# A decoder layer with routed experts: a new order of the first stage's steps, the table of sure blocks in seven parts, and two blocks inside the last steps

### What does this kernel compute?

```python
def reference(x, ctx, ...):
    # attention: q = x@Wqa@Wqb, kv = x@Wkva@Wkvb, rope, causal softmax, @Wout + bout
    x = layernorm(x + attn(x))
    # cross attention: allowed keys are j == i, or min(i, j) % 32 == 0
    x = layernorm(x + xattn(x, ctx, ctx))
    # experts: one of 4 by argmax of the gate
    idx = argmax(softmax(x @ Wg + bg))
    h = gelu(einsum('bld,edf->belf', x, W1) + b1)       # 128 -> 512
    y = einsum('belf,efd->beld', h, W2) + b2            # 512 -> 128
    x = layernorm(x + y[idx])
    return x
```

### What does the change do?

All four engines' steps get a new order of operations, and some operations move by a step (the copy of `qT` on ScalarE from step t to t+1, the reading of `ps3` for `rden` and `att` from t-4 to t-3, the rank of four tiles from t-11 to t-12, the routed store from t-14 to t-15), so that there are 79 steps instead of 78. PSUM banks are dealt out anew, and twelve rings of two buffers become rings of four, the diagonal `b2_d` shares a later buffer. The table of sure blocks, one chain of dependent operations at step 64, becomes seven parts, one at the start of each of the steps 64 to 70; a part waits for the part before. `all_steps` runs the second stage's block steps 0 and 1 after the steps 72 and 75; the waits that stood between the stages on TensorE move into block steps 0 and 2, and the table of the last blocks follows block step 1 instead of 0. No operation of the tiles or blocks is added or taken out, and TensorE's products stay as they are.

```diff
-SKEW = 14
+SKEW = 15
...
+BLOCKS_IN = (72, 75)
...
-        rc, rs, qk = (ring(n, 2, [P, QKW]) for n in ("rc", "rs", "qk"))
+        rc, rs, qk = (ring(n, 4, [P, QKW]) for n in ("rc", "rs", "qk"))
...
-        sm0, pr0, pr1 = (ring(n, 2, [P, H * SEQ // 2]) for n in ("sm0", "pr0", "pr1"))
-        o_s = ring("o_s", 2, [P, R * SEQ])
+        sm0, pr0, pr1 = (ring(n, 4, [P, H * SEQ // 2]) for n in ("sm0", "pr0", "pr1"))
+        o_s = ring("o_s", 4, [P, R * SEQ])
...
-        QK, PT, qTk = (ring(n, 2, [P, 2 * P]) for n in ("QK", "PT", "qTk"))
+        QK, PT, qTk = (ring(n, 4, [P, 2 * P]) for n in ("QK", "PT", "qTk"))
...
-        kx = ring("kx", 2, [P, 2 * G * SEQ])
-        pT = ring("pT", 2, [P, H * SEQ])
+        kx = ring("kx", 4, [P, 2 * G * SEQ])
+        pT = ring("pT", 4, [P, H * SEQ])
...
-        bA, bE, bC, bD = ps2, ps4, ps6, ps3
-        hid = [ps1, ps5, ps7, ps0]
+        bA, bC, bD = ps5, ps3, ps0
+        hid = [ps7, ps2, ps6, ps1]
...
+        def all_steps(eng, step, block_step, skew):
+            for t in range(TILES + SKEW):
+                step(t, t % UNROLL, t // UNROLL)
+                if t in BLOCKS_IN:
+                    block_step(BLOCKS_IN.index(t), BLOCKS_IN.index(t), 0)
+            for j in range(len(BLOCKS_IN), BLOCKS + skew):
+                block_step(j, j % UB, j // UB)
+
...
             def block_step(j, k, i):
+                if j == 0:
+                    after(pe, S.vc, TILES - 1)
+                    after(pe, S.q2c, TILES - 1)
+                    after(pe, S.pd, TILES - 1)
+                    after(pe, S.U, TILES - 1)
+                    after(pe, S.cxc, TILES - 1)
+                    after(pe, S.x2p, TILES - 1)
+                if j == 2:
+                    after(pe, S.LG, TILES - 1)
+                    after(pe, S.base, TILES // 4 - 1)
                 x_, h_, z_ = j, j - 1, j - 2
                 hw_ = wr[(k - 1) % 4]
                 hg = gl[(k - 1) % 2]
...
+            all_steps(pe, step, block_step, 1)
 
...
+            def note(ins):
+
+                count[0] += 1
+                ins.then_inc(S.sched_v, 1)
 
...
+            def sure_schedule(part):
+                dve.wait_ge(S.sched_v, count[0])
+                if part == 0:
+                    end = base[(SURE_TILES // 4 - 1) % 2][0:1, :]
+                    after(dve, S.base, SURE_TILES // 4 - 1)
+                    chain(tt(sure_i[:, 2, 0:EXPERTS], end, K.ebase[0:1, :], ALU.subtract))
+                    note(V.tensor_scalar(sure_i[:, 2, 0:EXPERTS], sure_i[:, 2, 0:EXPERTS], BLOCK.bit_length() - 1, None, ALU.arith_shift_right))
+                if part == 1:
+                    chain(V.tensor_copy(full, sure_i[:, 2, 0:EXPERTS]))
+                    note(tt(upto_, full.unsqueeze(1).broadcast_to([1, EXPERTS, EXPERTS]),
+                            K.upto[0:1, :].rearrange("p (a b) -> p a b", b=EXPERTS), ALU.mult))
+                if part == 2:
+                    chain(V.tensor_reduce(cum_, upto_, AX.X, ALU.add))
+                    tt(spread_, jb, cum_.unsqueeze(2).broadcast_to([1, EXPERTS, 32]), ALU.is_ge)
+                    V.memset(taken[:, EXPERTS:EXPERTS + 1], 0.0)
+                    V.tensor_scalar(low, cum_, float(SURE), None, ALU.min)
+                    note(V.tensor_scalar(full, full, -float(BLOCK), float(REGION), ALU.mult, ALU.add))
+                if part == 3:
+                    V.tensor_copy(taken[:, 0:1], low[:, 0:1])
+                    tt(taken[:, 1:EXPERTS], low[:, 1:], low[:, 0:EXPERTS - 1], ALU.subtract)
+                    note(V.tensor_reduce(sure_f[:, 7, :], spread_[:, 0:EXPERTS - 1].rearrange("p e j -> p j e"), AX.X, ALU.add))
+                if part == 4:
+                    V.tensor_copy(sure_i[:, 0, :], sure_f[:, 7, :]).then_inc(S.expert_done, 1)
+                    V.tensor_scalar(start_, t_[:, 0:1].broadcast_to([1, 32]), float(BLOCK), None, ALU.mult)
+                    note(tt(spread_, spread_, full.unsqueeze(2).broadcast_to([1, EXPERTS, 32]), ALU.mult))
+                if part == 5:
+                    tt(start_, start_, K.jrow[0:1, :], ALU.add)
+                    note(V.tensor_reduce(sure_f[:, 6, :], spread_.rearrange("p e j -> p j e"), AX.X, ALU.add))
+                if part == 6:
+                    tt(sure_i[:, 1, :], sure_f[:, 6, :], K.jrow[0:1, :], ALU.add).then_inc(S.sched_done, 1)
 
...
-                if t == SURE_AT:
-                    sure_schedule()
...
+                if 0 <= t - SURE_AT <= 6:
+                    sure_schedule(t - SURE_AT)
...
             def block_step_and_schedule(j, k, i):
                 block_step(j, k, i)
-                if j == 0:
+                if j == 1:
                     schedule()
 
-            block_steps(dve, block_step_and_schedule, 2)
+            all_steps(dve, step, block_step_and_schedule, 2)
 
 
```

More of the change, by code:

```diff
@@ L378, in setup @@
                     pe.wait_ge(S.setup_p, 6)
-                    mm(ps1[:], K.ones, b2_d[:], start=True, stop=True).then_inc(S.bv_ps, 1)
+                    mm(ps5[:], K.ones, b2_d[:], start=True, stop=True).then_inc(S.bv_ps, 1)
                 if t == 3:
@@ L400, in step @@
                     after_dma(pe, xT_loaded[s % 4], turn(i, s, 4))
-                    after_last(pe, (S.x1Tc, u - 6), (S.s5, u - 7), (S.vb, u - 1), (S.x1Tc, u - 7), (S.s5, u - 8), (S.vb, u - 2))
-                    mm(ps7[:, 0:QKW + G * DH], xT[s % 4][:], wqkv[:], start=True, stop=True).then_inc(S.qkv, 1)
+                    mm(ps1[:, 0:QKW + G * DH], xT[s % 4][:], wqkv[:], start=True, stop=True).then_inc(S.qkv, 1)
+                u, s = t - 8, k - 8
+                if live(u):
+                    after(pe, S.PTc, u)
+                    mm(ps6[:, 0:E], PT[s % 4][:, P:2 * P], V[s % 4][:], start=True, stop=True).then_inc(S.od, 1)
+                u, s = t - 12, k - 12
+                if live(u) and s % 4 == 3:
+                    after_last(pe, (S.x2Tc, u + 2), (S.oc, u + 8), (S.s5, u + 5), (S.attTc, u + 7), (S.x2Tc, u + 1), (S.oc, u + 7))
+                    after(pe, S.oh, i * 2 + s // 4)
+                    mm(ps4[:, 0:20], tri16[:], onehot[s // 4 % 2][:], start=True, stop=False)
+                    for n in range(4):
+                        m = mm(ps4[:, 4 * (n + 1):20], ones16[:], onehot[s // 4 % 2][:, 0:16 - 4 * n], start=False, stop=(n == 3))
+                    m.then_inc(S.rank, 1)
                 u, s = t - 10, k - 10
@@ L405, in step @@
                     after(pe, S.x2Tc, u)
[L406 to L410, removed]
+                    mm(ps0[:, 0:EXPERTS], x2T[s % 4][:], W.Wg, start=True, stop=True).then_inc(S.gate, 1)
                 u, s = t - 3, k - 3
                 if live(u):
-                    after_last(pe, (S.qTc, u + 2), (S.oc, u - 1), (S.pTc0, u - 1), (S.qTc, u + 1), (S.oc, u - 2), (S.pTc0, u - 2))
+                    after_last(pe, (S.vc, u - 3), (S.pTc1, u - 1), (S.vc, u - 4), (S.pTc1, u - 2))
                     for q in range(4):
[L415 to L425, removed]
+                        m = tr(ps5[:, q * P:(q + 1) * P], pr1[s % 4][:, q * P:(q + 1) * P], K.ident)
                     m.then_inc(S.pT1, 1)
@@ L442, in step @@
[L442 to L450, removed]
+                    after_last(pe, (S.LG, u - 9), (S.PTc, u - 7), (S.sub0, u - 1), (S.LG, u - 10), (S.PTc, u - 8), (S.sub0, u - 2))
@@ L451, in step @@
+                    mm(ps0[:, 0:G * SEQ], ident16[:], mask16[:], start=True, stop=False).then_inc(S.mk0, 1)
+                u, s = t - 4, k - 4
+                if live(u):
+                    after(pe, S.base, i * 2 + (s - 7) // 4 - 1)
+                    after(pe, S.attn, u)
+                    tr(ps4[:, 0:P], att[s % 4][:], K.ident).then_inc(S.attT, 1)
                 u, s = t - 1, k - 1
@@ L458, in step @@
                     m.then_inc(S.scores, 1)
+                u, s = t - 3, k - 3
+                if live(u):
+                    after_last(pe, (S.U, u - 5), (S.qTc, u + 2), (S.x1p, u - 2), (S.pTc0, u - 1), (S.U, u - 6), (S.qTc, u + 1))
+                    for q in range(4):
+                        m = tr(ps6[:, q * P:(q + 1) * P], pr0[s % 4][:, q * P:(q + 1) * P], K.ident)
+                    m.then_inc(S.pT0, 1)
+                u, s = t - 6, k - 6
+                if live(u):
+                    after_last(pe, (S.attTc, u + 2), (S.x2Tc, u - 4), (S.oc, u + 2), (S.s5, u - 1), (S.attTc, u + 1), (S.x2Tc, u - 5))
+                    after(pe, S.Z, u)
+                    after(pe, S.prodT, u)
+                    mm(ps4[:, H:5 * H], QK[s % 4][:, P:2 * P], Z[s % 4][:, 0:4 * H], start=True, stop=True)
+                    mm(ps4[:, 0:H], prodT[s % 4][:], K.hmask, start=True, stop=True).then_inc(S.sc, 1)
@@ new lines, in step @@
+                u, s = t - 8, k - 8
+                if live(u):
+                    after_last(pe, (S.vb, u + 8), (S.x1Tc, u + 2), (S.cxc, u - 1), (S.vb, u + 7), (S.x1Tc, u + 1), (S.cxc, u - 2))
+                    after(pe, S.U, u)
+                    after(pe, S.cs, u)
```

(164 more changed lines are left out.)

332 lines of the change are left out of this document (111 added, 221 removed).

### What did one profiled run look like?

The page is one execution under the profiler, slowest core; times in us unless marked ns, Lnnn a source line. Parts: engine busy times, 40 slices in busy tenths (PEclk is TensorE's granted clock), DMA queues, the critical chain, the costliest instruction groups (busy, mean ns, idle before and its releaser), DMA issues.

```text
span 684.9 us, 19317 instructions
## 1 busy us (share of the span) xinstructions
PE 627.6 (92%) x6050; PEld 509.4 (74%) x6050; DVE 556.1 (81%) x2582; ACT 510.9 (75%) x1936; POOL 466.1 (68%) x785
## 2 busy tenths in 40 slices
PE   4789999999999999999999999997867999999970
PEld 3467888888888888888888888886755677677750
DVE  2479999999999999999999999998754566655650
ACT  2799999999999999999999999995522433433320
POOL 5345567787777877778777777774644677676773
PEclk9899999999999999999999999999956999999995
DMA  4100111111111111111111111102503554554200
GB/s 125 37 27 27 32 29 33 48 34 33 49 33 38 45 32 49 33 33 42 40 38 45 33 42 40 34 26 94 166 13 105 157 158 133 154 168 131 69 29 11
DMA packets 43830, 42.14 MB, mean 62 GB/s; under 512 B 7934, under 2 KB 35621, under 8 KB 43730
## 3 DMA queue, kind: packets, MB, share of 16 engines
q1 hardware_dynamic: 37408, 31.77, 16.5%
q0 software_dynamic: 4480, 8.53, 3.6%
q10 hardware_dynamic: 1842, 0.61, 0.4%
HBM read 30.47 MB, written 11.20 MB: 61 GB/s over the span
## 4 chain that ended last, share of the span: by engine, by line
DVE 57%; issue 13%; POOL 13%; PE 9%; ACT 5%; DMA 1%; SPq 0%; POOLq 0%; DVEq 0%
POOL out L1121 9%; DVE Z L864 3%; DVE on L1018 3%; DVE nmx L907 3%; DVE nmx L954 3%; DVE nmx L910 3%; DVE sm L925 3%; POOL rstd L1117 3%; DVE x L896 2%; DVE st L980 2%; DVE nm L976 2%; DVE x L931 2%; DVE rden L815 2%; DVE U L876 2%; PE ps L544 2%
## 5 line engine op out<-in xcount | busy, mean ns | idle before, releaser
L703 ACT ACTIVATE gl<-ps,wr 128x512 f32<-128x512 f32 x76 | 52.1, 687 | 85.3 <-PE ps L544 83.6
L1121 POOL DMA_INDIRECT out<-on,ids x76 | 81.4, 1071 | 42.7 <-DVE on L1018 25.0
L1098 POOL DMA_INDIRECT routed_rows<-x,ipos x64 | 67.6, 1056 | 55.9 <-POOL x L1095 54.9
L1103 POOL TENSOR_TENSOR kx<-qTk,cst 128x512 f32<-128x512 f32 x64 | 66.6, 1041 | 44.5 <-ACT qTk L692 40.6
L544 PE MATMUL ps<-xrT,wr 128*128 128x512 f32 x152 | 70.8, 610 | 0.9 <-DVE xrT L1014 0.9
L550 PE MATMUL ps<-wr,gl 128*128 128x128 f32 x608 | 71.3, 275 | 0.1
L550 PEld LDWEIGHTS ps<-wr,gl 128*128 128x128 f32 x608 | 69.5, 192 | 0.8 <-issue 0.5
L679 ACT ACTIVATE pr<-ps,nmx 128x64 f32<-128x64 f32 x256 | 62.8, 372 | 0.0
L669 ACT ACTIVATE pr<-ps,nmx 128x64 f32<-128x64 f32 x256 | 60.1, 330 | 0.8 <-DVE nmx L907 0.8
L544 PEld LDWEIGHTS ps<-xrT,wr 128*128 128x128 f32 x152 | 28.4, 197 | 29.9 <-issue 29.9
L1069 POOL TENSOR_TENSOR rstd<-ve,cst 128x1 f32<-128x1 f32 x64 | 36.1, 565 | 20.7 <-DVE ve L838 20.3
(11 more groups left out here) (203 smaller groups left out, 2259.6 us busy)
## 6 DMA issues: line engine op xcount, KB each, us to landing
wr<-wpack SPq DMA_DIRECT2D x19, 514.5 KB
xr<-routed_rows SPq DMA_DIRECT2D x19, 264.0 KB, 2.9
xT<-xT_in SPq DMA_DIRECT2D x64, 64.0 KB, 2.3
x_in<-x SPq DMA_DIRECT2D x64, 64.0 KB, 2.2
cT<-cT_in SPq DMA_DIRECT2D x64, 64.0 KB, 2.0
routed_rows<-padrows SPq DMA_DIRECT2D x7, 264.0 KB, 2.5
b2b<-b_rows SPq DMA_DIRECT2D x19, 64.0 KB
out<-on,ids POOLq DMA_INDIRECT x76
```

The lines of the kernel that those rows point to most:

```text
L703: nc.scalar.activation(gl[(k - 1) % 2][:, fc, :], hid[fc][:], ACT.Gelu, bias=wr[(k - 1) % 4][:, FF + FC * E + fc:FF + FC * E + fc + 1]).th ...
L1098: Q.indirect_dma_start(xs, bass.IndirectOffsetOnAxis(ipos[s // 4 % 2][:, (s % 4):(s % 4) + 1], 0), x2[s % 8][:], None, bounds_check=DUMMY ...
L1103: tt(kx[s % 2][:].rearrange("p (b g k) -> p b g k", b=2, g=G), qTk[s % 2][:, P:2 * P].rearrange("p (b k) -> p b k", b=2).unsqueeze(2).broa ...
L1121: Q.indirect_dma_start(out, bass.IndirectOffsetOnAxis(ids[(k - 2) % 4][:, q:q + 1], 0), on[(k - 2) % 4][:, q, :], None, bounds_check=TOKEN ...
```

### How fast was the old version?

| | |
|---|---|
| time, median of 3 runs | 687.53 us (686.87 to 688.21) |
| profiled execution | 686.81 us, span 684.9 us |
| busy: PE, DVE, ACT, POOL | 627.6, 556.1, 510.9, 466.1 us |
| PE weight load (PEld) | 509.4 us |
| first block's transposes start at | 517.63 us |

### What was predicted before the run?

The prediction took VectorE, ScalarE and TensorE as almost fully busy in the full pipeline, so the gain had to come from the stage's ends: 687.5 - 4 (table) - 2 (handoff) - 7 (fill and drain) = 674 us, range 661 to 687.

### What happened to the run time?

Change in run time: +7.0%.

The changed kernel takes 735.63 us (median of 4 runs, 733.84 to 738.47), the kernel before 687.35 us in the same comparison: a ratio of 1.0696 (95% interval 1.0654 to 1.0738), 48 us slower. The profiled execution took 733.84 us, its span is 731.9 us.

What follows compares the result with a forecast made beforehand.

Steps and rivals of the forecast that it cites:

- at most some 2% in the full pipeline: Full pipeline: VectorE, ScalarE and TensorE are busy 97.6 to 99.3 of 100 us, so reordering can win some 2% at most.
- strongest way to the other side: Full pipeline: the new order opens waits, 4% over about 390 us, 16 us, giving 697 us; chance of slower 0.14.
- the table of sure blocks in seven parts: Chain of the sure table, 4.9 us: waits between its operations hide behind the tiles' work, winning 4 us.
- the handoff: Last ranks to first hidden products, 3.0 us: with block 0's rows transposed after step 72, 2 us won.
- fill and drain: Both ends of the stage: some 14 us idle, half of it filled by rings of four and another order, some 7 us.

### Why was the prediction wrong?

The main cause: the new order puts four of VectorE's operations that have both inputs in SBUF beside operations of GpSimd on SBUF tiles (`gr`, `onehot` and `d` beside the product `kx` of 1.05 us, x1 beside the sum `qk` of 0.52 us), and there they stand still. In the changed kernel the subtraction `d` took 683 ns on the mean instead of 226, x1 631 instead of 384, `onehot` 904 instead of 177 and `gr` 775 instead of 152, while operations that read PSUM changed by at most some 50 ns. VectorE sets the pace of the full pipeline there, so a step of the pipeline, the time from one tile to the next, grew from 7.24 to 8.17 us, and 55 steps cost 51.4 us. With `gr`, `onehot` and `d` moved two places ahead, and all the rest of the change left in, the kernel took 698.6 us instead of 735.6; with x1 moved as well, 684.8 us. These two moves give back 50.8 us. A probe, a sum of two 128x16 tiles that is read by nobody, was added to the kernel before: the kernel took 699.4 us with it in a place ahead of `kx`, where it took 0.17 us in every step, and 730.4 us with it four operations later, where it took 0.16 to 1.97 us (39.3 us in all instead of 10.7). The rival, that the round of waits between the engines had become longer, fell with the first move.

The Trainium skill states the mechanism (SBUF — State Buffer, "Who interferes with whom"): VectorE and GpSimd share a pair of ports under an exclusive lock, "A DVE instruction with two SBUF inputs contends with a GpSimd instruction that reads SBUF", and the order of issue decides who is stopped. The traces agree where GpSimd's record begins first: `d` at 323.14 us, behind `kx` at 322.98, ended 0.11 us after it. In the kernel with three operations moved `d` at 317.63, ahead of `kx` at 317.85, took 0.24 us. But the starts in the records do not always tell who is stopped: in one step of four of the changed kernel `d` began 0.11 us ahead of `kx` and still took 1.27 us (314.83 against 314.94).

Point by point:

- The prediction held that the same operations in a new order can win at most some 2% in the full pipeline. That bound was not passed: with all four operations moved the step was 7.28 us, no shorter than the 7.24 before. The step that failed is that the stage was then left out of the sum, at nothing, as if an order could cost little. It cost 12.9% there (8.17 against 7.24 us), 51.4 us.
- The prediction's strongest way to the other side named the right place, the full pipeline, and put it at 4% and 16 us. It came, with 12.9% and 51 us. Its mechanism, new waits between engines, was not the one: waits showed up on ScalarE and TensorE, behind a VectorE that was stopped. The trace before bore a sign of it: `Z`, also with two inputs in SBUF, took 452 ns there beside GpSimd's `prodT` and 258 in the changed kernel, and x1 384 against the 343 that it takes undisturbed. The prediction did not set VectorE's operations against GpSimd's.
- It counted 4 us for the table of sure blocks in seven parts. This was mis-sized: with the three operations moved, the kernel took 698.6 us with the parts spread and 700.1 with the same parts at once, 1.5 us, of which the traces place 0.7 us in the stretch that holds the table. How much more the longer chain of before would have cost in the new order was not tried.
- It counted 2 us for the handoff, with the first block's rows transposed ahead of the last ranks. The runs fit this size and do not show it clear of noise: without blocks inside the last steps the kernel with the three moves took 700.8 us against 698.6, with overlapping intervals, and the traces place 1.4 us behind tile 63. The hidden products now start within 0.3 us of the last ranks.
- It counted 7 us for fill and drain, half of the idle time there. This was mis-sized. The fill won nothing: `rc` of tile 8 starts at 58.0 us instead of 56.3, and at 56.0 to 57.5 in the kernels with operations moved. From `rc` of tile 63 to the hidden products the way fell from 65.2 to 59.8 us, which holds the table and the handoff too; with 0.7 and 1.4 for those, about 3 us are left for the order of the drain and the shorter chain of the table, which no run parts.

So the gains that the sum counted are there, at 5.4 us between the traces instead of 13, and were buried under ten times as much. Freed of the stops by the four moves, the change is worth 0.5% (ratio 0.9946, interval 0.9923 to 0.9968).

### What carries over to other kernels?

Before an order is changed on VectorE, mark its operations with both inputs in SBUF and see in the timeline what GpSimd runs beside their old and their new places; in the changed kernel a start 0.16 us behind that of a 1.05 us operation of GpSimd cost `d` 0.77 us. Look also at when GpSimd's operation had its input, as a start shortly ahead of it did not always save `d`. Do not take a busy share as proof that a stage is as it was: count the instructions per 100 us, since an engine that stands still inside an operation counts as busy (here 97.4 us with 419 instructions against 97.8 with 479). And when a part of a kernel is bound by one engine's list, a new order has no floor under its loss, so its risk belongs in the range as much as the gain at the ends.

### What did the runs show of the hardware that was not expected?

An operation of VectorE was stopped ahead of the start that the profile shows for GpSimd's. In the kernel with the probe under `kx`:

```profile
366.12 1.06 POOL L1102 DMA_INDIRECT routed_rows<-x,ipos  x1 [0.87 <-POOL x L1099]
...
366.61 1.69 DVE L976 TENSOR_TENSOR dum<-cst 128x16 f32<-128x16 f32 x1
367.21 1.05 POOL L1107 TENSOR_TENSOR kx<-qTk,cst 128x512 f32<-128x512 f32 x1
```

The probe began 0.60 us ahead of `kx`, while GpSimd still issued its indirect store, and ended at 368.30, with `kx` (368.26). `kx`'s input had been copied by 366.25 (ScalarE's copy began at 365.77 and took 0.48 us). The indirect store alone stops nothing of this kind: the early probe began during it in 37 steps and took 0.16 to 0.17 us.

What parts the two cases in the traces is whether the copy that `kx` waits for had ended when VectorE's operation began. Where it had ended, 0.29 to 0.39 us earlier, every operation with two inputs in SBUF that began during the store was stopped: 12 `d` and one `onehot` in the changed kernel and 13 late probes, 1.15 to 1.97 us each. Where it ended later, none was: among them 73 of `d`, `gr` and `onehot` in the kernel with three operations moved and the 37 early probes, 0.16 to 0.24 us each. The lead over `kx` does not part them: the stopped ones began 0.06 to 0.88 us ahead of its record, the others 0.12 to 1.01. So it looks as if the next operation in GpSimd's list, with its wait over, stops VectorE already. That is a sorting of the traces' steps; no run changed the end of the copy alone.
